# Stacked copies of q and k written to every third row instead of 32 neighbouring rows

## The edit

The destination of each stacked copy was the 32 neighbouring rows from 32 * row; it is now the rows row, row + 3, row + 6 and so on up to row + 93. `qs` and `ks` change together, so row 3d + i of both holds part i of feature d, and the sum over 96 rows has the same terms. Sources, sizes, order, waits and matmuls stay.

```diff
@@ -986,7 +986,7 @@
                 else:
                     src, row = lo, lo_row
                     sp_.wait_ge(T.S[name + "_lo"], 2 * L + t + 1)
-                sp_.dma_start(buf[row * HD:(row + 1) * HD, t * QUAD:(t + 1) * QUAD, :], src[:, t, :]).then_inc(T.S[("stack1", "stack2")[t]], 16)
+                sp_.dma_start(buf[row:3 * HD:3, t * QUAD:(t + 1) * QUAD, :], src[:, t, :]).then_inc(T.S[("stack1", "stack2")[t]], 16)
```

## The computation

```python
x = _layernorm(x + gcn(x, adj, ...))          # layer 0
x = _layernorm(x + gated_gnn(x, adj, adj))    # layer 1, three steps
q = (x @ Wq + bq).reshape(b, n, 8, 32)        # layer 2
k = (x @ Wk + bk).reshape(b, n, 8, 32)
scores = einsum('bqhd,bkhd->bhqk', q, k) / sqrt(32)
scores = scores + (1.0 - adj) * -1e9
out = einsum('bhqk,bkhd->bqhd', softmax(scores), v) @ Wo + bo
x = _layernorm(x + out)
...                                           # layer 3: attention again, with -inf mask, projection and norm
```

## Where the time went without the edit

| what | value |
|---|---|
| time, median of 3 runs | 301.34 us (301.04 to 301.79) |
| time of the profiled execution | 300.83 us |
| span of its slowest core, core 7 | 299.0 us (the others 293.2 to 298.1) |
| PE busy | 248.0 us, 83% |
| DVE busy | 239.2 us, 80% |
| ACT busy | 160.8 us, 54% |
| POOL busy | 83.0 us, 28% |
| chain that ended last: DMA `ks<-k_lo` | 3% of the span |
| `ks`, `qs` transfers, 128 KB each | 48, median 3.5 to 3.9 us to landing |

### Its profile

The page is one execution under the profiler, slowest core; times in us unless marked ns, Lnnn a source line. Parts: engine busy times, 40 slices in busy tenths (PEclk is TensorE's granted clock), DMA queues, the critical chain, the costliest instruction groups (busy, mean ns, idle before and its releaser), DMA issues. The chain is left out here.

```text
span 299.0 us, 5958 instructions; the slowest of 8 cores (293.2 to 299.0 us)
## 1 busy us (share of the span) xinstructions
PE 248.0 (83%) x2148; PEld 160.2 (54%) x2148; DVE 239.2 (80%) x605; ACT 160.8 (54%) x424; POOL 83.0 (28%) x85
## 2 busy tenths in 40 slices
PE   5685998999999999996797899979797989895600
PEld 5464654445464645553565777665474767674400
DVE  2499795578466699899895999997777799999795
ACT  3423470664435474352584999836088699872000
POOL 0159113352605334282340000023230000006262
PEclk9786999999999999999997999999989799999575
DMA  6992000032002020003556100001918010000002
GB/s 159 287 346 105 0 3 0 1 70 55 18 20 52 18 53 2 1 0 85 111 95 82 45 12 2 2 1 38 144 33 141 20 54 3 2 3 2 0 28 113
DMA packets 18381, 16.51 MB, mean 55 GB/s; under 512 B 9904, under 2 KB 16176, under 8 KB 18224
## 3 DMA queue, kind: packets, MB, share of 16 engines
q1 hardware_dynamic: 18352, 16.14, 22.7%
HBM read 6.69 MB, written 1.05 MB: 26 GB/s over the span
## 5 line engine op out<-in xcount | busy, mean ns | idle before, releaser
L623 ACT ACTIVATE p_sb<-sp,s_min 128x256 f32<-128x256 f32 x128 | 63.3, 499 | 11.0 <-PE bank L500 6.2
L840 DVE CUSTOM_DVE_ANT_0 sp<-bank,neg_mask 128x256 f32<-128x256 f32 x128 | 48.1, 420 | 12.7 <-issue 11.0
L500 PE MATMUL bank<-ident,p_sb 128*128 128x128 f32 x256 | 37.0, 282 | 0.9 <-ACT pt L644 0.5
L902 POOL TENSOR_SCALAR veB<-mvB 128x2 f32<-128x2 f32 x12 | 3.1, 260 | 111.3 <-DVE mvB L674 111.0
L866 DVE COPY pt<-bank 128x512 f32<-128x512 f32 x48 | 32.0, 685 | 1.2 <-PE bank L500 0.9
L500 PEld LDWEIGHTS bank<-ident,p_sb 128*128 128x128 f32 x256 | 29.6, 144 | 5.8 <-issue 2.0
L470 PE MATMUL bank<-ks,qs 96*128 96x256 f16 x128 | 24.6, 284 | 8.9 <-DMA ks<-k_lo 7.0
L931 POOL TENSOR_TENSOR keep<-tz,hF 128x512 f32<-128x512 f32 x12 | 17.9, 1493 | 47.7 <-ACT tz L575 47.7
L262 PE MATMUL bank<-af_hi,W_hi 128*128 128x512 f16 x72 | 27.3, 379 | 0.0
L263 PE MATMUL bank<-af_hi,W_lo 128*128 128x512 f16 x72 | 27.3, 379 | 0.0
L623 ACT ACTIVATION_READ_ACCUMULATOR p_sb<-sp,s_min 128x1 f32 x128 | 24.4, 191 | 0.0
(11 more groups left out here) (129 smaller groups left out, 594.8 us busy)
## 6 DMA issues: line engine op xcount, KB each, us to landing
raw_b<-in_weights SPq DMA_DIRECT2D x1, 2304.0 KB, 16.4
qs<-q_hi SPq DMA_DIRECT2D x16, 128.0 KB, 3.5
ks<-k_hi SPq DMA_DIRECT2D x16, 128.0 KB, 3.5
raw_a<-in_weights SPq DMA_DIRECT2D x3, 512.0 KB, 11.7
rows<-in_x SPq DMA_DIRECT2D x4, 256.0 KB, 6.8
raw_a<-in_weights SPq DMA_DIRECT2D x4, 256.0 KB, 8.2
qs<-q_lo SPq DMA_DIRECT2D x8, 128.0 KB, 3.9
ks<-k_lo SPq DMA_DIRECT2D x8, 128.0 KB, 3.5
```

Source lines behind the costliest of these rows:

```text
L500: last = nc.tensor.transpose(bank[:, i * P:(i + 1) * P], T.p_sb[:, u % 3, j, m * P:(m + 1) * P], ident[:, :])
L623: nc.scalar.activation(T.p_sb[:, u % 3, j, :], T.sp[:, u % 3, j, :], ACT.Exp, bias=T.s_min[:, u % 3, j:j + 1], scale=-1.0, accum_out=T.sum ...
L840: V.tensor_tensor_reduce(out=T.sp[:, u % 3, j, :], in0=T.SC[:, j * N:(j + 1) * N], in1=neg_mask[:, L, r % KT, :], scale=1.0 / (WS * WS), s ...
```

## Forecast, written ahead of the run

The prediction took the landing of backed-up copies, for which TensorE's score products wait, as the bound: 60% of 2.4 us on two k_lo transfers, 1.4 us, gives 301.3 - 1.4 = 299.9 us, range 297.9 to 301.9.

## On the chip

The edit saved 2.9% of the run time.

The changed kernel takes 292.21 us (median, 291.79 to 293.72) where the kernel before takes 301.19 us (300.74 to 301.79) in the runs beside it: a ratio of 0.971, 95% interval 0.967 to 0.975, faster by 9.0 us. A repetition gave 291.15 against 301.33 us, ratio 0.966 (0.962 to 0.970). The prediction was 299.9 us with a range down to 297.9: the way is right, the size is missed by far. Four of the experiments ran on another chip, on which a die was clocked lower in nearly every execution, so they have no ratio. On that chip the kernel before takes 304.7 us and not 301.2, so the kernel times that were expected for these four are to be read by their distance from the kernel before.

The account below looks back on a forecast made before the run.

Parts of the forecast that it names:

- the plateau of 143 GB/s: Stacked copies: from 211.5 us on the busy DMA engines move about 143 GB/s, a written-side limit; each transfer falls 0.35 us behind.
- the forecast's rival of no gain: Stacked copies: the plateau is the engines' own rate for 1 KB pieces, nothing moves, 301.3 us; within 0.3% had 0.37.
- the two k_lo transfers: Last k_lo transfers of a stage, on the path with 3.88 and 4.13 us; without backlog they would give 2.4 us.
- a cut of 1.1 us: TensorE's waits for the copies: a cut of 1.1 fits inside each of 4 waits, 1.75 us each.
- the floor: Landing of the k_lo transfers: 2.8 us, the least disturbed transfer, taken for each of the two if the backlog vanished.
- the discount: Gain on the k_lo landings: 60% of 2.4 us counted, 1.4 us, as backlog only shrinks and other engines take over waiting.
- The forecast's rival for a slower kernel: Spread rows collide with other transfers in flight; both path landings rise to 5.3 us, 2.6 us more, 303.9 us; slower had 0.12.

## Looking back

### Why the prediction had the way right and the size wrong

The change moves the destination rows of the stacked q and k copies from 32 neighbours to every third of 96 rows. It made the kernel 9.0 us faster (301.19 to 292.21 us); forecast were 1.4 us.

- **The cause was right.** The forecast read the plateau of 143 GB/s, with the DMA engines busy throughout, as a limit on the side that is written, which spreading the rows would lift. After the change the same stage shows bursts of 300 to 350 GB/s with rests between them, and the median landing falls from 3.6 to 2.3 us. That also answers the forecast's rival of no gain, in which the plateau was the engines' own rate for pieces of 1 KB: the pieces are the same, and the bursts reach twice the rate. With every second row of 0 to 63 for two of the three parts of a stack the plateau stays at 148 GB/s; with every second row of 32 to 95 for them the mean is 198 GB/s. So it is the region over which a transfer's rows lie, not the gap between them. The Trainium skill, page "SBUF — State Buffer", section "Door 1: The DMA port swizzle", says that rows 0 to 63 reach no more ports than rows 0 to 31, while rows from 64 on reach the other eight. By that rule the trace agrees, in the plateau and in the mean above.
- **Wrong: only two waits were counted.** The forecast took the two k_lo transfers that it saw on the chain that ended last, 3.88 and 4.13 us. That chain was followed back to 205.95 us only, the start of the second attention layer. The first layer has two such waits of its own, and all four count: TensorE's wait for the copies was 7.0 us in four waits and is 0.7 us now, 6.3 us less. The number 7.0 stood in the forecast, and was used only to check that a cut of 1.1 us fits inside each wait.
- **Wrong: the floor and the discount.** The fastest landing of before, 2.8 us, was taken as undisturbed. It was not: the median is now 2.3 and the minimum 2.2 us, and the two transfers on the chain land in 2.32 and 2.23 us, which is 3.5 us less together, where the forecast had 2.4 us at most. The further cut to 60% for waits that other engines would take over had no row behind it. With only the first set of copies spread, the stretch from the first copy to the first output store took 144.1 us (median of the cores), as with all spread (144.1), against 152.9 before. With only the second set spread the kernel stayed at 0.997 of before. So the gain comes through the waits for the first set, and 6.3 of their 7.0 us came back.
- **Missed: the clock.** The forecast's sum had no term for it. After these waits, of about 2 us each, a core could fall from the 2.4 GHz level to 1.2 GHz, which took 1.7 us of clock each time. On the slowest core of before this came behind three of the four waits, 5.1 us; over all 8 cores it came 16 times before the change and not once after it. In one execution with the slow first copies, two cores waited 6.8 and 6.5 us, one was throttled for a loss of 5.1 us and the other not at all, and from the first copy to the first output store they took 154.6 and 149.3 us. With zero matmuls in the waits and the copies still slow, no core was throttled behind them, and the median stretch fell from 152.9 to 150.1 us, while 144.1 us needs the faster copies. The Trainium skill, page "TensorE: Matmul & The Clock Gate", section "HAM oscillation — how this bites in real kernels", says that waits for a DMA can throttle TensorE again, so that the work after them starts slow; in its case the waits are about 3 to 5 us. Here the clock fell behind waits of 1.9 to 2.2 us, three times on the slowest core, and not at once: in one of them the matmuls went on at 214.6 us, and the window from 215 us is the first under full clock; on other cores the same waits passed without it.

The main cause of the 9.0 us, then: the transfers that open each stage of attention backed up at about 143 GB/s, because the rows of each lay in one region of SBUF, and TensorE, with VectorE behind it, waited for them four times, 7.0 us in all. On the slowest core 6.3 us of waiting and some 5.1 us of half clock went away, 11.4 us against a stretch shorter by 154.9 - 144.3 = 10.6 us; the 0.8 us between them are not explained. By the median core the gain is 152.9 - 144.1 = 8.8 us, of which some 2.8 us is the clock (by the run with zero matmuls) and 6 us the wait. The forecast's rival for a slower kernel, landings of 5.3 us on the path, did not come: the waits for the copies no longer reach 1 us.

### What to carry to other kernels

Look at the rows a transfer writes, not only at its bytes: when the DMA engines are busy throughout and yet move half of what single slices show, try to spread each transfer's destination over rows on both sides of row 64. Here it cost nothing, since the order of the contraction rows could be chosen. Price a wait that starts a stage by the waiting engine's total over all its occurrences, since the chain may reach back over a part of the span only, and then look at the granted clock just behind each of them. Of the two sets of copies here the one that opens the stage was worth the work; the other, equally slow, gave 0.3% by itself.

### What the runs showed of the hardware

- 128 KB transfers into 32 neighbouring rows, issued every 0.6 us, sink to 143 GB/s with the DMA engines busy for 9 tenths or more of every slice; spread over 96 rows, the same engines reach 300 to 350 GB/s in bursts, and the median transfer lands in 2.3 us. So the busy share of these engines did not say at which rate they moved data.
- Transfers issued later, slow as they were, hardly held up the ones before them: the wait for the first set was 0.6 to 0.7 us with the second set spread and 0.7 to 1.2 us with it slow, and the stretch had the same median of 144.1 us.
- The throttling is not certain. The same wait of about 2 us was followed by half clock on some cores of an execution and not on others. With such waits the cores of one execution differed by up to 5.3 us in this stretch (149.3 to 154.6 us), after the change by 0.8 us (143.5 to 144.3 us).
